# Graph convolution and transformer stack in fp32 on one core: scores inside the left product, attention left undivided, weights centred on chip, context a half later

## The chip, the cores and the metric

One core of a Trainium2 chip runs the whole kernel. The metric is the device time of one execution in microseconds. Every number below is of that core. The engines are TensorE (PE; its weight loads are PEld), VectorE (DVE), ScalarE (ACT), GpSimd (POOL) and SyncE (SP, which only issues DMAs here).

## The reference

The input is x, 64 graphs of 128 nodes with 384 features, and a 0/1 adjacency of 64 x 128 x 128. First comes a graph convolution of two layers, then a residual and a layer norm; then a transformer block (attention and feed-forward) and again residual and norm. The change touches the graph convolution alone:

```python
def layer(h, params):
    wl, b_l, ws, b_s, wr, b_r, g, beta = params
    u = jnp.einsum('bid,bjd->bij', h, h) / temper
    a = jax.nn.softmax(u, axis=-1)
    delta = a * adjacency_matrix
    attn = delta / (jnp.sum(delta, axis=-1, keepdims=True) + 1e-10)
    hl, hs, hr = h @ wl.T + b_l, h @ ws.T + b_s, h @ wr.T + b_r
    ctx = (attn * upper) @ hl + diag_a[..., None] * hs + (attn * lower) @ hr
    o = (ctx - mean) / jnp.sqrt(var + 1e-12) * g + beta     # mean, var of ctx over its 384 features
    return (jax.nn.relu(o), None)
x = _layernorm(x + relu_output_of_layer_2)
```

## The kernel before

The kernel has three phases, one behind the other: graph convolution, attention, feed-forward. Only phase_graph_conv is touched. It works graph by graph: the 128 nodes lie on the partitions, and all weights stay in SBUF. Every fp32 product that needs its accuracy is made of three matmuls in the fp32r format (three_passes): high times high, high times low, low times high, where a "high part" is a rounded copy, made on ScalarE, and a "low part" is the value less its high part, made on VectorE or GpSimd.

The order of the work is written out by hand. A half is one layer of one graph; there are 128 of them (half_no), and they alternate: layer 0 of graph t (called half A in the prediction), then layer 1 of graph t-1 (half B). steps() runs the first seven and the last nine halves as straight code and the rest in a hardware loop of eight halves per turn. Each engine has its own half() with its instructions in the order in which it executes them; they are tied by semaphores, whose counts are the number of the half.

In one half TensorE does (L732 to L771): the left product hl (9 matmuls of 384 columns), in half A the transposes of the other layer's hidden rows (next_transposes), the right product hr, the two transposes of the attention, the self product hs, the scores of the next half in plain fp32 (scores, p_u), and the context product: 6 matmuls, upper attention times hl and lower attention times hr, into one of two banks.

VectorE (L566 to L643) takes the maximum of the scores, multiplies the exponentials by the adjacency with a sum (L593), adds the previous half's context and self part (context_sum, L514), divides (L601, L608, L614, with masks for upper and lower, and L624 for the diagonal), adds the biases of the three products (with_bias, L564), makes the attention's and hr's low parts (L629, L634), the mean and variance of the graph norm (L519 to L534), in half B the low part of the next input and the residual, in half A statistics of the outer norm. ScalarE (L411 to L462) makes the exponentials, the high parts, and applies the norms in two passes each (centre, scale). GpSimd (L342 to L375) raises the variances to -1/2 (L311, L334), makes hl's and the hidden rows' low parts (L357, L235), and multiplies by gain and adds shift for both layers (L323, L328). SyncE loads x, the transposed x, the adjacency and the weights, and stores x1.

## Time and profile before

| | |
|---|---|
| median of 3 runs | 2527.18 us (2523.57 to 2528.53) |
| the profiled execution | 2523.98 us, of which span 2522.3 us |
| mean granted TensorE clock over the span | 0.984 |
| busy share of the span: PE, DVE, ACT, POOL | 96%, 68%, 44%, 43% |
| graph convolution | from the start to about 958 us |
| attention, feed-forward | about 958 to 1680 us, and from there to the end |

The busy shares are means over three phases with different limits, so for a change in one phase they have to be read there: a stretch of time with the busy time of each engine, then the order of the instructions in one pair of halves, and for the two ends of the phase their own rows, as the steady order does not hold there. A matmul's duration in a row is that of its whole way through the array; the time that it takes from the next is the distance between two starts.

### The profile page before, as it was taken

The page shows a single profiled execution, that of the slowest core. Times are in us where ns is not written, and L with a number is a line of the kernel's source. Part 1 is how long each engine was busy: PE and PEld are TensorE (multiplying, and loading weights), DVE is VectorE, ACT ScalarE, POOL GpSimd, SP SyncE. Part 2 cuts the span into 40 slices and gives each one's busy share as a digit, 9 for nine tenths or more (in the row PEclk, how much of TensorE's full clock was granted, in tenths as well). Part 3 has the DMA queues.
Part 4 walks back from the last instruction along what each step waited for, and adds up shares of the span by engine and source line. Part 5 has one row for each costly group of instructions (what it writes and reads, how often), then busy time and mean ns, then how long its engine had stood idle before and what let it go on. Part 6 is the DMA issues. An engine that isn't in the chain of part 4 may idle for free. (4 is left out here: it accounts for less than half of the span.)

```text
span 2522.3 us, 50683 instructions
## 1 busy us (share of the span) xinstructions
PE 2425.0 (96%) x16672; PEld 2205.7 (87%) x16672; DVE 1716.0 (68%) x4566; ACT 1122.2 (44%) x2588; POOL 1089.8 (43%) x1199
## 2 busy tenths in 40 slices
PE   7999999999999995999999999969999999999997
PEld 7999999999999984888888888859999999999997
DVE  7999999999999982555555555553555555555555
ACT  4555555555555552555555555542222222222221
POOL 4666666666666671122222222241343334333344
PEclk9999999999999997999999999989999999999999
DMA  4111111111111112122222122140111111111110
GB/s 153 46 49 42 45 49 45 43 47 45 49 42 45 49 41 82 43 64 64 64 64 64 57 64 68 63 152 13 51 47 53 37 43 52 42 50 37 56 45 25
DMA packets 105574, 138.09 MB, mean 55 GB/s; under 512 B 11505, under 2 KB 102129, under 8 KB 105457
## 3 DMA queue, kind: packets, MB, share of 16 engines
q1 hardware_dynamic: 105456, 136.43, 17.0%
q8 instruction: 85, 1.39, 0.2%
q14 instruction: 33, 0.26, 0.0%
HBM read 98.64 MB, written 37.75 MB: 54 GB/s over the span
## 5 line engine op out<-in xcount | busy, mean ns | idle before, releaser
L1508 ACT ACTIVATE c_hid<-c_p_f,c_b_col 128x512 f32<-128x512 f32 x192 | 132.4, 690 | 509.8 <-PE c_p_f L1647 503.9
L1554 DVE CAST c_hid_hi<-c_hid 128x512 fp32r<-128x512 f32 x192 | 103.8, 541 | 315.0 <-ACT c_hid L1508 315.0
L1664 PE MATMUL c_p_f<-c_w_hi,c_hid_hi 128*128 128x384 f32 x768 | 258.7, 337 | 4.7 <-DVE c_hid_lo L1556 4.7
L1665 PE MATMUL c_p_f<-c_w_lo,c_hid_hi 128*128 128x384 f32 x768 | 258.3, 336 | 0.0
L1666 PE MATMUL c_p_f<-c_w_hi,c_hid_lo 128*128 128x384 f32 x768 | 257.9, 336 | 0.0
L1645 PE MATMUL c_p_f<-c_xT_hi,k_w_hi 128*128 128x512 f32 x576 | 230.6, 400 | 1.2 <-DVE c_xT_lo L1540 1.2
L1647 PE MATMUL c_p_f<-c_xT_hi,k_w_lo 128*128 128x512 f32 x576 | 226.9, 394 | 0.0
L1646 PE MATMUL c_p_f<-c_xT_lo,k_w_hi 128*128 128x512 f32 x576 | 225.5, 391 | 0.0
L1456 POOL TENSOR_TENSOR c_r_rms<-c_mean_sq,k_exponent 128x1 f32<-128x1 f32 x64 | 49.2, 769 | 405.3 <-DVE c_mean_sq L1573 405.3
L1005 POOL TENSOR_TENSOR b_x_bo<-b_x_res,b_rows 128x384 f32<-128x384 f32 x64 | 66.7, 1042 | 315.5 <-DVE b_y L1158 280.6
L1025 ACT ACTIVATE b_prob<-b_prob,b_neg_max 128x128 f32<-128x128 f32 x512 | 163.8, 398 | 46.5 <-DVE b_neg_max L1098 46.4
L1556 DVE TENSOR_TENSOR c_hid_lo<-c_hid,c_hid_hi 128x512 fp32r<-128x512 f32 x192 | 158.2, 824 | 6.6
L1664 PEld LDWEIGHTS c_p_f<-c_w_hi,c_hid_hi 128*128 128x128 f32 x768 | 144.6, 188 | 13.4 <-DVE c_hid_lo L1556 5.8
L311 POOL TENSOR_TENSOR a_rstd<-a_var_eps,k_exponent 128x1 f32<-128x1 f32 x128 | 70.7, 552 | 195.6 <-DVE a_var_eps L529 195.6
L1092 DVE SCALAR_TENSOR_TENSOR b_prob<-b_p_sp,b_adj_in 128x512 f32<-128x512 f32 x128 | 82.4, 685 | 105.7 <-PE b_p_sp L1191 105.7
L1665 PEld LDWEIGHTS c_p_f<-c_w_lo,c_hid_hi 128*128 128x128 f32 x768 | 144.6, 188 | 8.3
L442 ACT ACTIVATE a_hl_hi<-a_hl 128x384 fp32r<-128x384 f32 x128 | 67.3, 526 | 189.0 <-DVE a_hl L564 189.0
L1666 PEld LDWEIGHTS c_p_f<-c_w_hi,c_hid_lo 128*128 128x128 f32 x768 | 144.6, 188 | 0.0
L194 PE MATMUL a_p_hs<-a_w_hi,a_hT_hi 128*128 128x384 f32 x384 | 140.4, 366 | 0.0
L357 POOL TENSOR_TENSOR a_hl_lo<-a_hl,a_hl_hi 128x384 fp32r<-128x384 f32 x128 | 130.8, 1022 | 12.6 <-ACT a_hl_hi L442 12.6
L194 PE MATMUL a_p_hl<-a_w_hi,a_hT_hi 128*128 128x384 f32 x384 | 131.4, 342 | 4.7 <-DVE a_w_lo L223 4.0
L194 PE MATMUL a_p_hr<-a_w_hi,a_hT_hi 128*128 128x384 f32 x384 | 134.1, 349 | 0.0
(205 smaller groups left out, 7544.4 us busy)
## 6 DMA issues: line engine op xcount, KB each, us to landing
x_scratch<-k_x_out SPq DMA_DIRECT2D x128, 192.0 KB, 1.9
c_x_in<-x_scratch SPq DMA_DIRECT2D x32, 768.0 KB, 4.5
k_x_ring<-x_scratch SPq DMA_DIRECT2D x68, 192.0 KB, 2.4
a_xT_in<-in_x_T_dram SPq DMA_DIRECT2D x64, 192.0 KB, 2.5
k_x_ring<-in_x_dram SPq DMA_DIRECT2D x64, 192.0 KB, 2.3
b_x_res<-x_scratch SPq DMA_DIRECT2D x64, 192.0 KB, 2.8
out_dram<-c_o_out SPq DMA_DIRECT2D x64, 192.0 KB, 1.9
a_adj_in<-in_adj_dram SPq DMA_DIRECT2D x64, 64.0 KB, 2.0
```

Source lines behind the costliest of these rows:

```text
L194: eng.matmul(out, a_hi, b_hi, start=start, stop=False)
L357: pool.tensor_tensor(hl_lo[:, :], hl[:, :], hl_hi[:, :].bitcast(F32), ALU.subtract).then_inc(s_hl_lo, 1)
L1025: e = act.activation(prob[n.odd][:, w, t, :], prob[n.odd][:, w, t, :], ACT.Exp, bias=neg_max[n.odd][:, w * T + t:w * T + t + 1])
L1508: act.activation(hid[:, :], p_f1[par][:, :], ACT.Silu, bias=b1_col[:, f:f + 1]).then_inc(s_silu, 1)
L1554: dve.tensor_copy(hid_hi[par][:, :], hid[:, :]).then_inc(s_hid_hi, 1)
L1556: dve.tensor_tensor(hid_lo[par][:, :], hid[:, :], hid_hi[par][:, :].bitcast(F32), ALU.subtract).then_inc(s_hid_lo, 1)
L1645: pe.matmul(p_f1[par][:, :], w1_hi[:, k, c], xT_hi[p][:, k, :], start=(k == 0), stop=False)
L1646: pe.matmul(p_f1[par][:, :], w1_hi[:, k, c], xT_lo[p][:, k, :], start=False, stop=False)
L1647: mm = pe.matmul(p_f1[par][:, :], w1_lo[:, k, c], xT_hi[p][:, k, :], start=False, stop=(k == KC - 1))
L1664: pe.matmul(p_f2[b][:, 0:D], hid_hi[par][:, c], w2_hi[:, f, :], start=(f == 0), stop=False)
L1665: pe.matmul(p_f2[b][:, 0:D], hid_hi[par][:, c], w2_lo[:, f, :], start=False, stop=False)
L1666: mm = pe.matmul(p_f2[b][:, 0:D], hid_lo[par][:, c], w2_hi[:, f, :], start=False, stop=(f == FC - 1))
```

## The change

In words, per part:

- Scores. The high and low parts of the transposed rows are kept beside the left weights in one tensor of 512 columns (wh_hi, wh_lo), so the left product gives hl in columns 0 to 383 and the scores in 384 to 511 (p_lrl). The fp32 score matmuls and p_u are gone.
- Attention. The adjacency is multiplied by three masks (upper, lower, diagonal) once per graph on GpSimd (adjacency_parts); VectorE multiplies the exponentials by two of them with a sum, and by the diagonal with a sum. It is not divided. The weighted row sum (denominator) is put as a 385th column of the context, so that the eps of the norm comes out scaled.
- Centring. The rows of the weights and the biases have their mean over the features taken away on chip at the start (row_means on VectorE, then ScalarE), so the context has mean zero; the graph norm is then a sum of squares on ScalarE (variance), the power on GpSimd, and one scaling (norm). Layer 0's gain and shift are applied behind the transposes on ScalarE (gain_cols), layer 1's stay on GpSimd.
- Order. The context of half n is made in half n+1, between the right and the self product; the hidden transposes in half A are those of the norm of half n-2. The attention's transposes come last in a half.
- Division of work. Bias adds of left and right are one instruction of 768 elements (projections), their high part is one on ScalarE, both low parts are on GpSimd (projection_lo); the hidden rows' low part moves from GpSimd to VectorE. The outer norm is one pass on ScalarE (outer_norm, with shift2 from VectorE), a graph later than before.

```diff
             @block.sync
+                for m in (L, R, SELF):
+                    sp.dma_start(flat(w_raw[m][:, :, :]), w_gcn[0, m]).then_inc(s_wload[m], 16)
...
             @block.gpsimd
+                def adjacency_parts(n, d):
...
+                    pool.tensor_tensor(adj_parts[slot][:, :, :], adj_in[p][:, :].unsqueeze(1).broadcast_to([128, 3, S]),
+                                       masks[:, :, :], ALU.mult).then_inc(s_adj_parts, 1)
...
+                def half(n):
+                    if n.first:
+                        weights_lo(0, SELF)
+                        adjacency_parts(n, 1)
+                        weights_lo(1, L)
                     else:
...
+                        projection_lo(n.no - 1, n.before, s_hl_lo)
+                        if n.norms:
+                            norm_scale(n.no - 2)
+                        projection_lo(n.no - 1, 1 - n.before, s_hr_lo)
+                    if n.layer == 1 and n.norms:
+                        gain_and_shift(n.no - 2, n.batch(-2))
+                    if n.odd:
+                        if n.has_batch(-4):
+                            outer_scale(n.batch(-4))
+                        if n.has_batch(1):
+                            adjacency_parts(n, 1)
+                    if n.static and n.no == 1:
+                        weights_lo(1, R)
+                        weights_lo(1, SELF)
+                        pool.wait_ge(s_rows[1], 16 * 5)
+                    if n.late:
+                        norm_scale(n.no - 1)
...
             @block.scalar
+                    wait(act, s_p_hs, 1 if n.first and d == 1 else n.no)
+                    act.activation(h_hi(0), xT_in[p][:, :, :], ACT.Copy).then_inc(s_hi[0], 1)
...
+                def variance(q, par):
+                    act.wait_ge(s_ctx_s, q + 1)
...
+                    act.activation(square[:, :], ctx_s[par][:, :], ACT.Square, scale=float(D) ** -0.5,
+                                   accum_out=var[:, 0:1]).then_inc(s_var, 1)
...
+                def half(n):
+                    if n.norms:
+                        variance(n.no - 2, n.par)
+                    if not n.first:
+                        attention_hi(n.no - 1)
+                    if n.layer == 1 and n.has_batch(1):
+                        input_hi(n, 1)
+                    if n.norms:
+                        norm(n.no - 2, n.par, n.layer, n.batch(-1 - n.layer))
...
+                    act.activation(expo[:, :], p_lrl[:, 2 * n.layer, D:D + S], ACT.Exp, bias=exp_bias[:, 0:1],
+                                   scale=TEMPER_INV, accum_out=sums[n.par][:, 2:3]).then_inc(s_exp, 1)
+                    if n.layer == 1 and not n.last and n.has_batch(-4):
+                        outer_norm(n.i, n.off - 4)
+                    if n.first:
+                        input_hi(n, 1)
+                        weights_hi(1, L, True)
+                        rows_centred(0)
+                    elif n.layer == 0 and not n.late:
+                        transposed(n, n.batch(-1))
+                    projections_hi(n.no)
+                    if n.static and n.no == 1:
+                        weights_hi(1, R, True)
+                        weights_hi(1, SELF, True)
+                        rows_centred(1)
+                    if n.late:
+                        variance(n.no - 1, 1 - n.par)
+                        norm(n.no - 1, 1 - n.par, 0, n.batch(-1 + n.layer))
+                        transposed(n, n.batch(-1 + n.layer))
...
             @block.vector
+                def row_means(l, m):
...
+                    dve.tensor_reduce(to[:, :], of, AX.X, ALU.add, negate=True).then_inc(s_rsum, 1)
...
+                    dve.scalar_tensor_tensor(out=attn[:, :, :], in0=expo[:, :].unsqueeze(1).broadcast_to([128, 2, S]),
+                                             scalar=1.0, in1=adj_parts[slot][:, 0:2, :], op0=ALU.mult, op1=ALU.mult,
+                                             accum_out=sums[n.par][:, 0:1]).then_inc(s_attn, 1)
...
+                    if not n.first:
+                        projection_self(n.no - 1, n.before)
+                        if shifts:
+                            outer_mean(n.batch(-4))
+                        attention_lo(n.no - 1)
+                        if shifts:
+                            outer_var(n.batch(-4))
+                    scores_max(n)
+                    if n.first:
+                        row_means(0, SELF)
+                        row_means(0, 3)
+                    if n.layer == 1 and n.has_batch(1):
+                        input_lo(n, 1)
+                    if n.odd and n.has_batch(-3):
+                        residual(n.batch(-3), n.off - 3, n.ring_count(-3))
+                    attention(n)
+                    if shifts:
+                        outer_shift(n.batch(-4))
+                    denominator(n)
+                    if n.first:
+                        row_means(1, L)
+                        dve.wait_ge(s_rows_ready[0], 1)
...
+                    projections(n)
+                    if n.first:
+                        input_lo(n, 1)
+                        row_means(1, R)
+                        row_means(1, SELF)
+                        row_means(1, 3)
+                    if n.layer == 0 and not n.first and not n.late:
+                        hidden_lo(n.batch(-1))
+                    if not n.first:
+                        context_sum(n.no - 1, 1 - n.par)
...
+                row_means(0, L)
+                dve.wait_ge(s_hi[0], 1)
+                dve.tensor_tensor(h_lo(0), xT_in[0][:, :, :], h_hi(0).bitcast(F32), ALU.subtract).then_inc(s_lo[0], 1)
+                weights_lo(0, L)
+                row_means(0, R)
+                weights_lo(0, R)
...
             @block.tensor
+                def half(n):
...
+                    product(p_lrl[:, 2 * l, :], l, wh_hi[l][:, :, :], wh_lo[l][:, :, :]).then_inc(s_p_lu, 1)
+                    if l == 0 and not n.first and not n.late:
+                        transposes(n.batch(-1), n.no - 2)
...
+                    product(p_lrl[:, 1, 0:D], l, *(w[l][R - 1][:, :, :] for w in (w_rs_hi, w_rs_lo))).then_inc(s_p_r, 1)
+                    if not n.first:
+                        context(n.no - 1, n.before)
...
+                    product(p_hs[:, 0:D], l, *(w[l][SELF - 1][:, :, :] for w in (w_rs_hi, w_rs_lo))).then_inc(s_p_hs, 1)
+                    pe.wait_ge(s_attn, n.no + 1)
...
+                    for a in (UPPER, LOWER):
                         mm = pe.transpose(p_aT[:, a * 128:(a + 1) * 128], attn[:, a, :], ident[:, :])
                     mm.then_inc(s_aT, 1)
```

In the code of before, a wait and the instructions behind it stand in the same order as in these functions; "late" is half 1 and half 126, where the next half needs the norm of the one just before it.

## Rows read from the trace of the kernel before

**Rows 1.** Windows, 100 to 900 us, busy of each engine, granted clock, DMA.

```profile
100.00:900.00 800.00, 795.91 (x4717) 752.84 (x4717) 744.38 (x2443) 447.35 (x1065) 518.86 (x562) 1.00 0.15 46
```

**Rows 2.** Timeline, TensorE, one pair: start, us, engine, line, operation.

```profile
402.06 0.34 PE L194 MATMUL a_p_hl<-a_w_hi,a_hT_hi 128*128 128x384 f32 x1
...
403.80 0.55 PE L680 MATMUL a_p_T<-k_ident,a_h_nat 128*128 128x128 f32 x3
...
404.10 0.42 PE L194 MATMUL a_p_hr<-a_w_hi,a_hT_hi 128*128 128x384 f32 x1
...
405.86 0.44 PE L745 MATMUL a_p_aT<-k_ident,a_attn 128*128 128x128 f32 x2
...
406.05 0.42 PE L194 MATMUL a_p_hs<-a_w_hi,a_hT_hi 128*128 128x384 f32 x1
...
407.70 0.83 PE L688 MATMUL a_p_u<-a_hT 128*128 128x128 f32 x6
...
408.59 0.41 PE L194 MATMUL a_p_ctx<-a_hl_hi,a_aT_hi 128*128 128x384 f32 x1
...
409.70 0.34 PE L194 MATMUL a_p_hl<-a_w_hi,a_hT_hi 128*128 128x384 f32 x1
...
416.46 0.34 PE L194 MATMUL a_p_hl<-a_w_hi,a_hT_hi 128*128 128x384 f32 x1
```

**Rows 3.** Timeline, TensorE, feed-forward, around nine matmuls of 512 columns.

```profile
1722.47 0.48 PE L1645 MATMUL c_p_f<-c_xT_hi,k_w_hi 128*128 128x512 f32 x1
...
1724.63 0.34 PE L1664 MATMUL c_p_f<-c_w_hi,c_hid_hi 128*128 128x384 f32 x1
```

**Rows 4.** Timeline, GpSimd and VectorE, low parts side by side.

```profile
407.06 1.01 POOL L357 TENSOR_TENSOR a_hl_lo<-a_hl,a_hl_hi 128x384 fp32r<-128x384 f32 x1
...
407.62 0.87 DVE L634 TENSOR_TENSOR a_hr_lo<-a_hr,a_hr_hi 128x384 fp32r<-128x384 f32 x1
...
408.03 1.32 POOL L235 TENSOR_TENSOR a_hT_lo<-a_hT,a_hT_hi 128x384 fp32r<-128x384 f32 x1
```

**Rows 5.** Lines, 100 to 900 us: names, shapes, count, busy, mean ns, idle.

```profile
L564 DVE TENSOR_TENSOR a_hl<-a_p_hl,a_rows 128x384 f32<-128x384 f32 x111 | 58.2, 524 | 0.0
...
L235 DVE TENSOR_TENSOR a_hT_lo<-a_xT_in,a_hT_hi 128x384 fp32r<-128x384 f32 x55 | 30.0, 545 | 0.0
...
L472 ACT ACTIVATE a_normed<-a_normed,a_rstd 128x384 f32<-128x384 f32 x111 | 68.4, 616 | 10.3
...
L311 POOL TENSOR_TENSOR a_rstd<-a_var_eps,k_exponent 128x1 f32<-128x1 f32 x111 | 61.0, 549 | 171.1 <-DVE a_var_eps L529 171.1
...
L442 ACT ACTIVATE a_hl_hi<-a_hl 128x384 fp32r<-128x384 f32 x111 | 58.4, 526 | 154.8 <-DVE a_hl L564 154.8
...
L504 DVE TENSOR_REDUCE a_neg_max<-a_p_u 128x1 f32<-128x128 f32 x111 | 30.4, 274 | 0.0
...
L426 ACT ACTIVATE a_expo<-a_p_u,a_exp_bias 128x128 f32<-128x128 f32 x112 | 41.2, 368 | 117.0 <-DVE a_exp_bias L506 117.0
```

**Rows 6.** Timeline, the head of the graph convolution.

```profile
7.27 1.16 ACT L409 ACTIVATE a_w_hi<-a_w_raw 128x1152 fp32r<-128x1152 f32 x1 [2.45 <-DMA a_w_raw<-in_w_gcn_dram]
...
9.97 0.66 PE L194 MATMUL a_p_hl<-a_w_hi,a_hT_hi 128*128 128x384 f32 x1 [4.00 <-DVE a_w_lo L223]
...
12.99 0.52 PE L194 MATMUL a_p_hr<-a_w_hi,a_hT_hi 128*128 128x384 f32 x1
...
21.43 2.62 POOL L223 TENSOR_TENSOR a_w_lo<-a_w_raw,a_w_hi 128x1152 fp32r<-128x1152 f32 x1 [2.72 <-ACT a_w_hi L409]
...
40.95 0.34 PE L194 MATMUL a_p_hl<-a_w_hi,a_hT_hi 128*128 128x384 f32 x1
```

**Rows 7.** Timeline, TensorE, the tail of the graph convolution.

```profile
921.50 0.34 PE L194 MATMUL a_p_hl<-a_w_hi,a_hT_hi 128*128 128x384 f32 x1
...
939.70 0.69 PE L194 MATMUL a_p_hl<-a_w_hi,a_hT_hi 128*128 128x384 f32 x1
...
958.02 0.87 PE L1216 MATMUL b_p_o<-k_ident,k_x_ring 128*128 128x128 f32 x3 [10.30 <-PEq L238]
```

More of the change, by code:

```diff
@@ L152, in phase_graph_conv @@
[L152 to L165 removed]
+        s_t, s_t_full = sem("s_t"), sem("s_t_full")
+        s_hi = [sem(f"s_hi{l}") for l in range(N_LAYER)]
+        s_lo = [sem(f"s_lo{l}") for l in range(N_LAYER)]
@@ L287, in _ @@
+                adjacency(Half(0, 0, 0), 2)
+                transposed_input(Half(0, 0, 0), 2)
+                loop(sp, half)
                 for t in range(n_batch - RING, n_batch):
-                    store(t, t % RING)
+                    store(t, t)
                     sp.wait_ge(s_y, t + 1)
@@ new lines, in _ @@
+                weights_hi(0, SELF, True)
+                act.wait_ge(s_gain_cols, 16 * 2 * KC)
+                loop(act, half)
+                last_ring = n_batch // RING - 1
+                variance(N_HALF - 2, 0)
+                attention_hi(N_HALF - 1)
+                outer_norm(last_ring, 0)
+                norm(N_HALF - 2, 0, 1, n_batch - 2)
+                outer_norm(last_ring, 1)
+                variance(N_HALF - 1, 1)
+                norm(N_HALF - 1, 1, 1, n_batch - 1)
+                outer_norm(last_ring, 2)
@@ L628, in half, with projection_self, attention_lo @@
+                def projection_self(q, layer):
+                    dve.wait_ge(s_p_hs, q + 1)
+                    wait(dve, s_ctx_s, q)
+                    dve.tensor_tensor(hs[:, :], p_hs[:, 0:D], rows[layer][:, SELF, :], ALU.add).then_inc(s_hs, 1)
+                def attention_lo(q):
                     dve.wait_ge(s_aT_hi, q + 1)
@@ L672, in _, with transposes @@
+                projection_self(N_HALF - 1, 1)
+                attention_lo(N_HALF - 1)
+                outer_statistics(n_batch - 3)
+                context_sum(N_HALF - 1, 1)
+                for b in (n_batch - 2, n_batch - 1):
+                    residual(b, b, 16 * (b // RING + 1))
+                    outer_statistics(b)
             @block.tensor
             def _(pe):
-                def transposes(count):
-                    wait(pe, s_t_full, count - 1)
+                def transposes(b, q):
+                    pe.wait_ge(s_normed, q + 1)
+                    wait(pe, s_t_full, b)
@@ L679, in transposes, with product @@
                     for k in range(KC):
[L680 removed]
+                        mm = pe.transpose(p_T[:, k * 128:(k + 1) * 128], normed[0][:, k * 128:(k + 1) * 128], ident[:, :])
                     mm.then_inc(s_t, 1)
[L683 to L686 removed]
+                def product(out, layer, moving_hi, moving_lo):
                     for k in range(KC):
[L688 to L689 removed]
@@ L761, in half @@
-                    if late:
-                        context_product()
-                        next_transposes()
-                    if first:
-                        input_scores(1, 0, 1)
-                    elif layer == 0:
-                        hidden_scores(q + 1, i * RING + off)
-                    elif not (last or no_next):
-                        input_scores(q + 1, i, off + 1)
-                    if not late:
-                        context_product()
-                steps(pe, half)
+                    if n.late:
+                        transposes(n.batch(-1 + n.layer), n.no - 1)
@@ L776, in phase_attention @@
+                loop(pe, half)
+                context(N_HALF - 1, 1)
 def phase_attention(nc, ident, exponent, x_ring, x2_out, s_x1_in, x1_stores, s_x2_in, s_store, x1, adj, w_split,
```

841 lines of the change are left out of this document (368 added, 473 removed).

## The prediction, made before the changed kernel was seen

> **What bounds the kernel now.** I read the busy time by stage first. From 100 to 900 us, inside the graph convolution that the change touches, TensorE is busy 795.9 of 800 us at a granted clock of 1.00, VectorE 744.4, GpSimd 518.9 and ScalarE 447.4 [rows 1]. So TensorE is the bound there; but VectorE, at 93%, is close behind, and what lies on three other engines has little room. Next the timeline of TensorE over one pair of halves (A, layer 0, then B, layer 1) [rows 2]: 402.06 to 416.46, 14.40 us, nearly all of it products. The two places to see are 403.80, where the transposes of the hidden rows start about 0.15 us after the left product has run out, and 407.70 to 408.59, the fp32 scores. Over the whole stage the rate is the same: left product of half 3 at 40.95 [rows 6], of half 125 at 921.50 [rows 7], so 880.55 us for 61 pairs, 14.43 us each.
>
> **The products of a pair.** Removed: two score products, 0.89 us in half A with the restart of the context behind it [rows 2]. Added: the left product moves 512 columns, not 384. The trace has nine such matmuls behind three transposes in the feed-forward: 1722.47 to 1724.63, 2.16 us [rows 3], the same form as the new left product, which also follows transposes. From the pair's own rows: transposes of the hidden rows 0.30; right product 1.65 behind them (1.76 less a wait of 0.10); six context matmuls 1.11 (408.59 to 409.70), of which 0.08 is the restart after fp32 work, so 1.03; self product 1.65, so 1.57 without that restart; attention transposes 0.16 [rows 2]. Half A is then 2.16 + 0.30 + 1.65 + 1.03 + 1.57 + 0.16 = 6.87, half B without hidden transposes 2.16 + 1.57 + 1.03 + 1.57 + 0.14 = 6.47, together 13.34. If nothing waited, a pair would save 14.43 - 13.34 = 1.09 us, and 61 pairs 66 us.
>
> **What waits next.** The context of half n now runs in half n+1, so everything behind it (context sum, variance, power, norm) has to end before the hidden transposes of half n+2, which stand 2.16 us into half A. I follow that loop; times count from the start of a half. VectorE's joint projection add reads 768 elements: 0.524 for 384 [rows 5] plus 384 more at about 1 ns is 0.92. Its high part on ScalarE is 0.526 [rows 5] plus 0.32, so 0.85. GpSimd takes both low parts now, 1.01 each [rows 4], and the power (0.549 [rows 5]) is queued between them, behind the first; then the norm on ScalarE, 0.616 [rows 5]. With hand-overs (my estimates: 0.1 towards GpSimd, 0.04 elsewhere) the normed rows are there 4.12 us after the projection add of half B begins: 0.96 + 0.95 + 0.97 + 0.58 + 0.66. The variance, which waits for the context sum behind that same add, ends before the first low part and costs nothing.
>
> The projection add stands behind attention, diagonal and denominator, some 0.9 us after attention starts. Half B is 6.47, so the transposes wait (attention start - 3.5) us or not at all. Scores end at 2.35, the maximum takes 0.274 and the exponential 0.368 [rows 5]; with the bias and the accumulator read (my estimate: 0.35) attention can start at 3.35, and there would be no wait. Against it stands one resource. VectorE's subtraction of two SBUF operands takes 0.545 us alone [rows 5] but 0.87 at 407.62, beside GpSimd's low part of 407.06; it ends when that has been done for 0.4 us, so it began at about 407.95, 0.89 after GpSimd. And GpSimd's next, at 408.03, takes 1.32 instead of 1.01 [rows 4]. The later one waits for the earlier, in both directions. The new attention reads exponentials and masked adjacency, both in SBUF, while in half B GpSimd runs two low parts, power, gain and shift, which I place at about -0.5, 0.5, 1.0, 1.95 and 3.0. The input's low part on VectorE (ready at 2.73) waits for the gain until 2.82 and holds the port to 3.22; the shift, queued first, takes it to 4.1; attention starts at 4.1 instead of 3.35, and the wait is 0.55 to 0.6. In half A the residual waits for the second low part, and the diagonal or the denominator for the new masking of the adjacency (1.0 on GpSimd), so that half A's projection add starts near 4.95. That fits into a half stretched to 7.4, and its hidden low part is ready by 6.5. A longer wait lets GpSimd start earlier in B, so the loop damps itself. Bounds: 0 (the attention wins) and 1.1 (every two-input operation of VectorE loses a turn). I take 0.55, from the row that shows this order.
>
> The Trainium skill (SBUF — State Buffer, Who interferes with whom) says that the second to issue fully blocks until the first finishes. The rows show it let in 0.89 us after the start of a 1.01 us instruction; by the page's rule the wait would be about 0.1 longer, and the time 6 to 8 us above mine. It speaks against a change that puts more two-input work of VectorE beside a fuller GpSimd.
>
> The steady part is then 61 x (1.09 - 0.55) = 33 us shorter. VectorE loses two separate adds, the batch statistics of the graph norm and a low part; none of that is worth anything by itself, as TensorE hid it.
>
> **What I cost at nothing, and its cover.** On TensorE the context moves past the self product and the attention transposes; it needs the attention's low part, ready about 1.7 us into the half, and both low parts on GpSimd, about 2.3 (half B) and 3.0 (half A), against its own place at 3.7 and 4.7: covered, by a margin of over a microsecond. ScalarE gets a squared sum and three small hidden-row operations for two passes of the norm; at 56% busy [rows 1] it hides them. SyncE's queue gets a wait of the adjacency load for GpSimd's masking, and x_T behind it waits for the next input's parts; both buffers are wanted two halves later, and a store behind them waits for nothing that is late. If that cover failed, the input's low part would be late in front of a left product, which is a wait of up to a load, some microseconds a pair; nothing in the rows points to it.
>
> **The head.** Here the row means of the weights are new, and they stand in front. Before, the left weights are on the chip at 7.27 and the first product starts at 9.97; half 3 starts at 40.95 [rows 6]. The maximum takes 0.274 for 128 elements and 384-element work 0.54 [rows 5], so a mean over 1152 is about 1.35 + 0.2. Left: landed 6.85 (its load is issued second, not third), mean 8.4, high 10.0, low 11.6, product. The self weights: mean 18.1 behind scores and right weights, centring in place and copy 20.9, low part on GpSimd 2.62 [rows 6] to 23.7. The self product of half 0 then runs at the lower clock level and ends at 27; the next input's high part waits for it, behind it come layer 1's left weights (30.2) and the bias rows (31.7), then projection add and input low part: half 1 starts at 33. Three more means (37.6) stand before the attention's low part; the right and self weights follow projection add 1 on ScalarE (to 47.5, rows 49.1); their low parts on GpSimd (to 50.2) stand before the power of layer 0's first result; norm, transposes, hidden rows, low part: half 2 starts at 54. At the lower clock (left product 9.97 to 12.99, 3.02 instead of 1.59 us [rows 6]) it lasts 8.3, and half 3 starts at 62.4: 21.5 us later than before. Bounds: 16 (all of it at the higher clock, loads early) and 27 (GpSimd's low parts blocked in turn by VectorE). The scattered gain columns are six loads with nothing waiting for them before 11 us; I give them nothing.
>
> **The tail.** Before, half 125 to 127 and on to the next phase: 921.50, 939.70, 958.02 [rows 7], 36.5 us. After: half A 7.4; from half 126 to 127 context, sum, variance, power, norm, transposes, hidden rows and low part end at 11.3 (before: 10.6 behind a 7.6 half); the last half at the lower clock 8.3, its context only after it, and sum, variance, power, norm, gain, shift, residual, statistics and output 12 more: 39.0. That is +2.5, between 0 and +5.
>
> **The sum.** -33 + 21.5 + 2.5 = -9 us. The profiled execution took 2523.98 (span 2522.3, 1.7 around it), the median of three 2527.18; 2524 - 9 = 2515, and with two of the three microseconds by which the median lies higher, 2517.
>
> **The rivals.** (1) No wait at the hidden transposes: attention gets the port before the shift. For it: VectorE as a whole has less to do. Against it: 408.03. 66 saved, 24 paid: -42, 2484. (2) Slower: the port. If masking and gain are themselves prolonged (to 1.32, as at 408.03) and VectorE's attention, diagonal and denominator lose a turn in both halves, the wait at the hidden transposes is 1.1; it decides from 0.70 (1.09 less 24/61). At 1.1 the steady part gains nothing: +24, 2550. (3) Same: the wait lies at 0.62 to 0.78, and the head eats the saving: 2522 to 2532. (4) The head costs half of what I think, as layer 1's means run while TensorE is waiting anyhow, with the wait as forecast: 2506.
>
> **How the numbers follow.** A difference of 0.2%, 5 us, is about what a measurement can tell. No wait 0.26; forecast with its neighbours (wait 0.3 to 0.62, or a cheaper head) 0.28; near balance 0.19; long wait 0.27. Faster: 0.26 + 0.28 = 0.54; same 0.19; slower 0.27. The likeliest single case is the forecast, 2517, by itself 2502 to 2530. The range takes in the no-wait case and most of the long wait: 2483 to 2547. At 0.1 us of wait for 6 us of time, the width is that of the wait's bounds.
>
> **What would show it.** Right: the left product's nine matmuls 2.1 to 2.2 us; pair period 13.8 to 14.0; the hidden transposes waiting about 0.5 us for ScalarE's normed rows; the attention of half B longer than alone by some 0.7; half 3 starting at 60 to 65. Wrong: transposes without a wait, or a wait in front of the context or of the next left product (then another loop is the bound), half 3 before 55, or 512-column matmuls over 0.25 us apart.

## The result and the profile after

| | before | after |
|---|---|---|
| median (4 runs each) | 2526.64 us (2523.57 to 2528.53) | 2567.57 us (2565.90 to 2569.48) |
| ratio | | 1.0167, 95% interval 1.0154 to 1.0180 |
| span, mean granted clock | 2522.3 us, 0.984 | 2565.8 us, 0.970 |
| start of the attention phase | 958.02 | 977.59 |

The change makes the kernel slower by 41 us, or 1.7%; 2517 was forecast, at most 2547. The graph convolution is 19.6 us longer, where -9 was forecast, and 1588.2 instead of 1564.3 us lie behind its end, +23.9, in phases that the change does not touch.

Steady part first. A window of the changed kernel (stretch, busy us of PE, PEld, DVE, ACT, POOL, clock, DMA):

```profile
100.00:900.00 800.00, 777.90 (x4167) 710.06 (x4168) 633.00 (x1770) 471.27 (x1151) 505.90 (x580) 1.00 0.16 48
```

TensorE is no longer full: 777.9 against 795.9 [rows 1], and VectorE fell from 744 to 633. The timeline of TensorE in one half A and into half B, the answer to [rows 2, 3]:

```profile
405.76 0.48 PE L742 MATMUL a_p_lrl<-a_wh_hi 128*128 128x512 f32 x1
...
408.39 0.55 PE L736 MATMUL a_p_T<-k_ident,a_normed 128*128 128x128 f32 x3 [0.28 <-ACT a_normed L467]
408.69 0.42 PE L742 MATMUL a_p_lrl<-a_w_hi,a_wh_hi 128*128 128x384 f32 x1
...
413.12 0.48 PE L742 MATMUL a_p_lrl<-a_wh_hi 128*128 128x512 f32 x1
...
415.27 0.33 PE L742 MATMUL a_p_lrl<-a_w_hi,a_wh_hi 128*128 128x384 f32 x1
```

Nine left-product matmuls, 413.12 to 415.27: 2.15 us. Half A takes 7.36 here, half B 6.53; from half 9 (113.85) to half 121 (892.40) 56 pairs take 13.90 us each. The transposes wait for ScalarE's normed rows, 24.9 us in all between 100 and 900 us. Of these, 7.7 lie in two halves that are not steady (7 and 121, see below); in the 56 pairs it is 17.3 us, 0.31 a pair. GpSimd and VectorE of the changed kernel, in the half B before that half A, answer to [rows 4]:

```profile
401.27 1.02 POOL L344 TENSOR_TENSOR a_o_nat<-a_normed,a_rows 128x384 f32<-128x384 f32 x1
402.02 0.68 DVE L621 TENSOR_TENSOR a_wh_lo<-a_xT_in,a_wh_hi 128x384 fp32r<-128x384 f32 x1
402.37 1.22 POOL L346 TENSOR_TENSOR a_o_nat<-a_o_nat,a_rows 128x384 f32<-128x384 f32 x1
402.66 1.22 DVE L577 SCALAR_TENSOR_TENSOR a_attn<-a_expo,a_adj_parts 128x256 f32<-128x256 f32 x1
404.24 0.96 DVE L598 TENSOR_TENSOR a_hlr<-a_p_lrl,a_rows 128x768 f32<-128x768 f32 x1
```

The input's low part (L621) lies over the end of the gain (L344), the shift (L346) behind it is stretched from 1.02 to 1.22, and the attention (L577) ends at 403.88, 0.29 us after the shift. It is put down with 1.22 us, where the shortest of this trace take 0.41 to 0.43.

Then the places that are not steady. Timeline from the start of half 5 of the changed kernel (76.17), ScalarE, GpSimd and TensorE:

```profile
76.96 0.85 ACT L453 ACTIVATE a_hlr_hi<-a_hlr 128x768 fp32r<-128x768 f32 x1 [3.51 <-DVE a_hlr L598]
77.71 0.69 ACT L513 ACTIVATE k_wq_hi<-a_w_raw 128x256 fp32r<-128x256 f32 x3
78.31 0.51 ACT L460 ACTIVATE a_square<-a_ctx_s 128x385 f32<-128x385 f32 x1
78.48 1.28 POOL L356 TENSOR_TENSOR k_wq_lo<-a_w_raw,k_wq_hi 128x256 fp32r<-128x256 f32 x3 [2.45 <-ACT k_wq_hi L513]
...
79.72 0.99 POOL L325 TENSOR_TENSOR a_hlr_lo<-a_hlr,a_hlr_hi 128x384 fp32r<-128x384 f32 x1
80.67 0.86 POOL L332 TENSOR_TENSOR a_rstd<-a_var,k_exponent 128x1 f32<-128x1 f32 x1
...
81.57 0.62 ACT L467 ACTIVATE a_normed<-a_ctx_s,a_rstd 128x384 f32<-128x384 f32 x1 [2.39 <-POOL a_rstd L332]
82.23 0.50 PEld L736 LDWEIGHTS a_p_T<-k_ident,a_normed 128*128 128x128 f32 x3 [4.17 <-ACT a_normed L467]
82.24 0.90 PE L736 MATMUL a_p_T<-k_ident,a_normed 128*128 128x128 f32 x3 [3.75 <-ACT a_normed L467]
```

This is a piece of the attention's weights, which the graph convolution prepares in passing (pieces_of): high part on ScalarE, low part on GpSimd. GpSimd's piece waits 2.45 us for ScalarE's, which stands behind the projections' high part; behind GpSimd's piece stand the next low part and the power. The transposes wait 3.75 us. In the kernel before, the same four halves take 7.66 to 8.09 us, next to nothing over the others. The pieces are made in halves 3 to 6 and 119 to 126, and it is the halves of layer 0, in which the hidden transposes are due, that grow. Here halves 5, 7, 121 and 123 take 12.11, 12.50, 13.43 and 11.59 us for it, 49.6 together instead of 4 x 7.36, so +20.2.

Head and tail, timeline of TensorE, the answers to [rows 6, 7]:

```profile
11.22 0.77 PE L742 MATMUL a_p_lrl<-a_wh_hi 128*128 128x512 f32 x1 [11.22 <-DVE a_wh_lo L553]
...
33.11 0.80 PE L742 MATMUL a_p_lrl<-a_wh_hi 128*128 128x512 f32 x1 [6.07 <-DVE a_wh_lo L621]
...
62.77 0.48 PE L742 MATMUL a_p_lrl<-a_wh_hi 128*128 128x512 f32 x1
...
930.49 0.48 PE L742 MATMUL a_p_lrl<-a_wh_hi 128*128 128x512 f32 x1
...
951.61 0.79 PE L742 MATMUL a_p_lrl<-a_wh_hi 128*128 128x512 f32 x1 [2.45 <-DVE a_wh_lo L625]
...
965.42 0.66 PE L754 MATMUL a_p_ctx<-a_hlr_hi,a_aT_hi 128*128 128x384 f32 x1 [5.27 <-POOL a_hlr_lo L325]
977.59 0.87 PE L1235 MATMUL b_p_o<-k_ident,k_x_ring 128*128 128x128 f32 x3 [9.92 <-PEq L219]
```

Half 1 starts at 33.11 and half 3 at 62.77. From half 125 to the next phase it is 47.1 us (before 36.5), with 5.27 us in which the last context waits for GpSimd's low parts. GpSimd has a power, gain, shift and another power before them:

```profile
960.04 0.55 POOL L332 TENSOR_TENSOR a_rstd<-a_var,k_exponent 128x1 f32<-128x1 f32 x1 [4.19 <-ACT a_square L460]
961.74 0.99 POOL L344 TENSOR_TENSOR a_o_nat<-a_normed,a_rows 128x384 f32<-128x384 f32 x1 [1.16 <-ACT a_normed L467]
...
964.28 1.96 POOL L325 TENSOR_TENSOR a_hlr_lo<-a_hlr,a_hlr_hi 128x384 fp32r<-128x384 f32 x2
```

Last, the attention phase. At each jump back of its hardware loop TensorE stands still for nothing that the profile shows. One such place before:

```profile
1162.65 0.50 PE L1188 MATMUL b_p_sp<-b_k,b_q 32*128 32x128 f32 x8 [2.12 <-issue]
```

The same place after:

```profile
1183.30 0.50 PE L1207 MATMUL b_p_sp<-b_k,b_q 32*128 32x128 f32 x7 [3.03 <-issue]
1186.06 0.57 PE L1207 MATMUL b_p_sp<-b_k,b_q 32*128 32x128 f32 x1 [2.26 <-issue]
```

The waits of TensorE from 1050 to 1600 us (total, times, longest), before:

```profile
PE b_p_sp L1188 <- issue: 8.1, 4, 2.3
```

and after:

```profile
PE b_p_sp L1207 <- issue: 20.7, 8, 3.0
```

Two stalls a turn instead of one, with seven matmuls between them. The mean granted clock is lower too. The same four turns, from the first stall on, before:

```profile
1160.50:1503.50 343.00, 334.87 (x3500) 290.52 (x3500) 190.63 (x384) 190.17 (x472) 82.65 (x96) 0.99 0.21 62
```

and after:

```profile
1180.30:1545.00 364.70, 344.05 (x3520) 297.59 (x3524) 191.21 (x385) 190.27 (x472) 82.38 (x96) 0.95 0.20 60
```

They are 21.7 us longer, nearly all of the 23.9. The rest, about 2 us, lies in the feed-forward (844.6 us from its first product to the end, before 842.5), which takes 842.5 to 847.3 us in the traces of either kernel's variants, so this part is within their scatter.

### The profile page after: what moved, and what is told of

Its sections match the earlier page's. It is cut to its first block and busy times, and to the rows that moved or that the text cites. A ratio compares the mean times of both kernels' runs of the same rounds, so it can differ in the third digit from the quotient of the medians.

```text
span 2565.8 us, 48122 instructions
## 1 busy us (share of the span) xinstructions
PE 2400.7 (94%) x15904; PEld 2150.2 (84%) x15904; DVE 1577.7 (61%) x3751; ACT 1142.1 (45%) x2674; POOL 1066.7 (42%) x1205
## 3 DMA queue, kind: packets, MB, share of 16 engines
q8 instruction: 88, 1.44, 0.2%
## 5 line engine op out<-in xcount | busy, mean ns | idle before, releaser
L325 POOL TENSOR_TENSOR a_hlr_lo<-a_hlr,a_hlr_hi 128x384 fp32r<-128x384 f32 x256 | 260.1, 1017 | 297.0 <-ACT a_hlr_hi L453 297.0
L453 ACT ACTIVATE a_hlr_hi<-a_hlr 128x768 fp32r<-128x768 f32 x128 | 108.5, 847 | 205.1 <-DVE a_hlr L598 193.1
L742 PE MATMUL a_p_lrl<-a_wh_hi 128*128 128x512 f32 x384 | 164.9, 429 | 22.2 <-DVE a_wh_lo L553 11.2
L743 PE MATMUL a_p_lrl<-a_wh_lo,a_wh_hi 128*128 128x512 f32 x384 | 153.6, 400 | 0.0
L744 PE MATMUL a_p_lrl<-a_wh_hi,a_wh_lo 128*128 128x512 f32 x384 | 153.0, 399 | 0.0
L577 DVE SCALAR_TENSOR_TENSOR a_attn<-a_expo,a_adj_parts 128x256 f32<-128x256 f32 x128 | 133.9, 1046 | 14.0 <-ACT a_expo L490 11.7
```

The lines of the kernel that those rows point to most:

```text
L325: pool.tensor_tensor(hlr_lo[:, m, :], hlr[:, m, :], hlr_hi[:, m, :].bitcast(F32), ALU.subtract).then_inc(done, 1)
L742: pe.matmul(out, hi, moving_hi[:, k, :], start=(k == 0), stop=False)
L743: pe.matmul(out, hi, moving_lo[:, k, :], start=False, stop=False)
L744: mm = pe.matmul(out, lo, moving_hi[:, k, :], start=False, stop=(k == KC - 1))
```

## Experiments: the attention's loop, which nobody had touched

TensorE has 1832 instructions in one turn of this loop: 876 matmuls, as many weight loads and 80 others, counted from its records between two jumps, the same in both kernels. One turn of the changed kernel:

```profile
1180.30:1270.90 90.60, 85.34 (x876) 73.96 (x876) 47.71 (x96) 47.56 (x118) 20.60 (x24) 0.96 0.20 59
```

The DMA queue q8, which the page calls "instruction", moved 1.39 MB in 85 packets before and 1.44 MB in 88 after, 16.4 KB each. At each of the two stalls above it has one such packet, here in 1179 to 1181 us and in 1183 to 1185 us:

```profile
q8 instruction: 1, 0.02, 6.1%
q8 instruction: 1, 0.02, 3.2%
```

My theory was that the stall is the load of the code behind a jump, and that the second depends on where the loop lies. The shifts below rest on a count that I had made in the source: 190 instructions fewer ahead of the loop in the changed kernel. That count was wrong. By TensorE's records, with a turn of the graph convolution's loop counted once, the attention's loop has 3729 instructions ahead of it in the changed kernel and 4063 in the kernel before: 334 more, not 190.

The shifts are all this edit, ahead of TensorE's loop, in which two waits make one instruction (66 more records for N = 66). The kernel before ran beside every group of runs, at 2525.6, 2526.4 and 2526.9 us, so differences between these groups hold to about 1 us; beside the three kernels with a single run it took 2529.32.

```diff
+                for _ in range(2 * N):
+                    pe.wait_ge(s_x[0], 16)
                 steps(pe, step)
```

**The kernel before, shifted by 66.**

> The kernel before, with 66 satisfied waits put in front of TensorE's attention loop, so that the loop's code lies 66 instructions later in TensorE's program; nothing else is changed. In the attention loop, which neither kernel's change touches, TensorE of the kernel before stands still once per turn, at the jump back (2.12, 1.52, 2.18 and 2.30 us at 1160.53, 1247.01, 1331.34, 1417.88, released by 'issue'); in the changed kernel it stands still twice per turn, 3.04 and 2.26 us with seven score matmuls between them, and a turn is 91 instead of 86 us. Counted in the program, the loop stands 190 instructions earlier in the changed kernel, which modulo 256 is 66 later. Theory 1, place of the code: the second stall is a second load of instructions, and it appears here too: two stalls per turn, 5.1 us together, the turn 91 us, the total about 22 us more than before, 2549 (2544 to 2554). Theory 2, something that the changed graph convolution leaves behind (buffers, DMA timing, clock) makes the second stall: no second stall here, total 2526 to 2530.

Measured: 2527.69 us, ratio 1.0003 (0.9992 to 1.0014), one stall a turn. A miss: either the theory or the count between the two kernels was wrong. It was the count: by the records 4129 instructions stand ahead of this loop, which is 400 more than in the changed kernel and no multiple of 256.

**The changed kernel, shifted by 190.**

> The changed kernel with 190 satisfied waits in front of TensorE's attention loop, so that the loop lies at the very place in TensorE's program where it lies in the kernel before. Theory 1, place of the code: one stall of 2.1 us per turn as before, turn 86 us, four turns 5.5 us shorter each, total 2567.6 - 22 = 2545 (2541 to 2550). Theory 2, left behind by the graph convolution: two stalls per turn remain, total 2567 to 2574.

Measured: 2554.05 us, 13.5 less than the changed kernel; one stall a turn, 8.6 us in all. That is above my 2541 to 2550, which gave the waits themselves no price: TensorE's first work of the attention comes 21.7 us later (999.30), its first scores 7.3 us later (1027.91 instead of 1020.63), and from there on the loop gives back 20. Place matters.

**Straight code.** TensorE's loop alone is written out.

```diff
-                steps(pe, step)
+                for n in range(-LEAD, n_batch + TAIL):
+                    step(Item(0, n))
```

> The changed kernel with TensorE's attention loop written out as straight code (TensorE alone; the other engines keep their loops). Theory 1, the stalls belong to the jump back and the load of the code behind it: no 'issue' stall between 1180 and 1460; 20.7 us of standing still go, and the slow stretches behind them (about 2.5 us each), so -30 us: 2537 (2533 to 2543). Theory 2, the stalls come from something periodic in the data (loads every eighth graph): they stay, total 2565 to 2570.

Measured: 2534.29 us, -33.3; TensorE has no wait at all between 1050 and 1600 us.

> The kernel before with TensorE's attention loop written out as straight code. In the changed kernel the same edit took the stalls at the jump away (5.2 us a turn with 3 us of slow clock behind them) and 33 us. Here a turn has one stall of 2.03 us in the mean: four of them and the slow stretch behind each, some 1.5 us, go: 2525.5 - 14 = 2512 (2508 to 2517). If the gain were that of a loop that is slower all along, and not of the jump, it would be as large as in the changed kernel, 33 us: 2493.

Measured: 2514.99 us, ratio 0.9952 (0.9935 to 0.9968), -11.4, again no wait. The two differ by 21.9 us: that is what the loop's place costs the changed kernel. With both written out, 1554.1 us lie behind the graph convolution in the changed kernel and 1554.8 in the kernel before: nothing of the 23.9 is left.

**By what rule the place decides.** Here each kernel has one profile and one time.

> The changed kernel with 256 satisfied waits in front of TensorE's attention loop. The shift by 190 took the second stall of a turn away; what is open is by what rule the place decides, as the kernel before shifted by 66, which by my count stands at the same place modulo 256 as the changed kernel, has no second stall. Rule 1, period 256 (and my count is wrong between the two kernels, as other instructions are put in): two stalls per turn stay, 'issue' in the loop about 21 us. Rule 2, period 512: one stall per turn, about 9 us. The total itself rises by the waits (190 of them cost 7 us at the start of the attention): 2575 to 2580 by rule 1, 2555 to 2562 by rule 2.

Measured: eight stalls, 22.1 us, again after seven matmuls; 2582.64 us. A shift by 256 brings the second stall back to its place.

> The changed kernel with 32 satisfied waits in front of TensorE's attention loop. In the changed kernel the second stall comes after seven of the first sixteen score matmuls, 17 instructions into the loop. If a block of instructions ends there, then 32 later in the program the loop starts 15 behind the start of a block, the next block is wanted only some 240 instructions later, and the second stall is gone: one stall, 'issue' about 9 us, total 2544 to 2551. If the second stall is tied to what the code does there and not to a block, it stays: 'issue' 21 us, total 2565 to 2570.

Measured: four stalls, 8.5 us; 2545.99 us, 21.6 less than the changed kernel (one run against a median of four).

> The kernel before with 322 satisfied waits in front of TensorE's attention loop, which puts the loop at the changed kernel's place modulo 512, as I count. Rule 2 (period 512): two stalls per turn, 'issue' in the loop about 21 us, a turn of 91 us. Rule 1 (period 256, with my count between the kernels off): one stall, about 9 us, as for the shift by 66. The 322 waits themselves make the attention start late, by 12 to 20 us.

Measured: four stalls, 7.9 us; 2546.83 us, as the waits make the first scores 22 us late. 322 is 66 and 256, and it behaves like 66: the period of 512 gets no support, and the count between the kernels was off.

> The kernel before with 132 satisfied waits in front of TensorE's attention loop. In the changed kernel the place decides with period 256 (shift by 256: two stalls again, after seven matmuls again; by 32 or 190: one). After the restart behind a jump the next packet of instructions arrives 4 us later in the changed kernel shifted by 190, where by my count the block ends 83 instructions into the loop; 4 us later in the kernel before shifted by 66 and by 322, and 8 to 9 us later in the kernel before itself. So in the kernel before the block ends not 83 but some 149 instructions into the loop, and a shift by 132 should put its end behind the seventh score matmul. Theory 1 (place in blocks of 256): two stalls per turn with seven score matmuls between them, 'issue' in the loop 19 to 22 us, a turn of 91 us, the total 2525 + 22 + 3 for the waits: 2550 (2545 to 2556). Theory 2 (the second stall needs something of the changed kernel besides the place): one stall per turn, 8 to 9 us, total 2526 to 2532.

Measured: 2542.62 us, ratio 1.0068 (1.0051 to 1.0084), one pair of stalls in each turn. Waits of TensorE, 1050 to 1600 us, in this kernel:

```profile
PE b_p_sp L1188 <- issue: 8.6, 4, 2.6
PE b_p_sp L1191 <- issue: 5.3, 4, 2.1
```

The second stall is there, in code that had never had it, behind 30 score matmuls instead of 7, as my place for the block's end was off, and shorter: 5.3 us in four turns, where the second stalls of the changed kernel make 9.2. A turn is 89.2 us (1161.67 to 1429.27, three turns) against 85.8. The time lies between my two ranges (2545 to 2556, 2526 to 2532) and in neither.

With the places from the records, one rule fits all eight. The loop of this kernel has 4195 instructions ahead of it, 466 more than the changed kernel's 3729, and its second stall comes 23 matmuls later, with their weight loads 46 instructions: together 512, twice 256. Counting the three waits at the loop's head, the second stall of the changed kernel lies 17 instructions behind the jump's target. If that is the end of a block and blocks are 256 long, the others follow:

| kernel | instructions ahead of the loop | target to the block's end | second stall |
|---|---|---|---|
| changed; shifted by 256 | 3729; 3985 | 17 | 2.0 to 2.8 us |
| before, shifted by 132 | 4195 | 63 | 0.6 to 2.1 us |
| changed, shifted by 190 | 3919 | 83 | none |
| before, shifted by 66; by 322 | 4129; 4385 | 129 | none |
| before | 4063 | 195 | none |
| changed, shifted by 32 | 3761 | 241 | none |

A period of 128 does not fit: the kernel before would have an end 67 instructions behind the target, close to the 63 of the shifted one, and it has no second stall. So the place decides, in both kernels and both directions. That what is waited for is code is an inference, from the packets at the stalls and from their size: 16.4 KB in 256 instructions is 64 bytes each.

## Experiments: inside the graph convolution

**Order of the weight pieces.** ScalarE's piece moves ahead of its projections_hi.

```diff
+                    for j in pieces_of(n):
+                        act.wait_ge(s_wload[j // KC % 3], 16 * (N_LAYER + 1 + j // (3 * KC)))
...
                     projections_hi(n.no)
...
-                    for j in pieces_of(n):
-                        act.wait_ge(s_wload[j // KC % 3], 16 * (N_LAYER + 1 + j // (3 * KC)))
```

> The changed kernel, with the high part of an attention-weight piece put ahead of the projections' high part in ScalarE's order, not behind it; GpSimd's order is unchanged. In the changed kernel four halves of layer 0 (5, 7, 121, 123) take 12.1, 12.5, 13.4 and 11.6 instead of 7.4 us, and the phase's end from half 125 on takes 47.0 instead of the 39.0 that I forecast. Theory 1, queue order: ScalarE makes the piece only after the projections' high part, GpSimd's low piece waits for it with the next half's low part and the power queued behind it (at 78.48 1.28 us, low part 79.72, power 80.67, norm 81.57, transposes 82.24 after 3.75 us idle). With the high part earlier, GpSimd's piece is done before the next half's work is due: these halves fall to 7.4 to 8.5, the total by about 20, 2548 (2543 to 2553). Theory 2, what costs is the piece itself, its 1.0 to 1.3 us on GpSimd and VectorE held up by it: the halves stay above 10 us, total 2562 to 2568. A loss is possible where ScalarE's piece delays the hidden rows' parts (0.7 us, four halves): +3 at most.

Measured: 2549.98 us, -17.6. The four halves take 8.37, 8.43, 8.20 and 8.42 us with the same work in them, and their transposes wait 1.2 to 1.4 us instead of 3.0 to 3.9. In this kernel GpSimd waits 1.22 us for ScalarE's piece instead of 2.45, and the next half's low part and power are in time:

```profile
84.47 1.70 POOL L356 TENSOR_TENSOR k_wq_lo<-a_w_raw,k_wq_hi 128x256 fp32r<-128x256 f32 x3 [1.22 <-ACT k_wq_hi L504]
84.69 0.85 ACT L453 ACTIVATE a_hlr_hi<-a_hlr 128x768 fp32r<-128x768 f32 x1 [0.31 <-PE a_p_ctx L756]
86.13 1.01 POOL L325 TENSOR_TENSOR a_hlr_lo<-a_hlr,a_hlr_hi 128x384 fp32r<-128x384 f32 x1
87.11 0.54 POOL L332 TENSOR_TENSOR a_rstd<-a_var,k_exponent 128x1 f32<-128x1 f32 x1
```

**The port.** So the prediction calls what VectorE and GpSimd wait for when both read operands in SBUF. The exponentials go to a PSUM bank that nothing uses.

```diff
-        expo = sb("a_expo", [128, S])
+        expo = bank("a_p_expo")[:, 0:S]
```

> The changed kernel with the exponentials written to a free PSUM bank and read from there, so that VectorE's attention and diagonal have one SBUF operand, not two; nothing else is changed. In the changed kernel the attention takes 1.05 us in the mean (0.43 where GpSimd is idle, 1.22 beside its gain and shift), and the hidden transposes wait for ScalarE's normed rows; a pair of halves takes 13.88 us. Theory 1, the wait for GpSimd's port as forecast: the attention falls to 0.45 to 0.55, the wait goes, the pair is 13.35 to 13.45, 61 pairs are 27 to 33 us shorter: 2537 (2533 to 2543). Theory 2, the loop over low part, power and norm is the bound by itself, the port adds little: the pair stays above 13.7, the total above 2556.

Measured: 2531.07 us, -36.5, ratio to the kernel before 1.0020 (1.0010 to 1.0029): more than theory 1 had (2533 to 2543), as it priced the steady pairs alone. Lines, 100 to 900 us, in the changed kernel (mean ns behind the busy time):

```profile
L577 DVE SCALAR_TENSOR_TENSOR a_attn<-a_expo,a_adj_parts 128x256 f32<-128x256 f32 x115 | 123.1, 1070 | 6.0 <-ACT a_expo L490 3.8
L736 PE MATMUL a_p_T<-k_ident,a_normed 128*128 128x128 f32 x174 | 32.0, 293 | 24.9 <-ACT a_normed L467 24.9
```

and with the exponentials in PSUM:

```profile
L577 DVE SCALAR_TENSOR_TENSOR a_attn<-a_p_expo,a_adj_parts 128x256 f32<-128x256 f32 x118 | 49.1, 416 | 6.0 <-ACT a_p_expo L490 4.3
L736 PE MATMUL a_p_T<-k_ident,a_normed 128*128 128x128 f32 x175 | 30.4, 283 | 5.2 <-ACT a_normed L467 5.2
```

The attention falls from 1070 to 416 ns, the wait from 24.9 to 5.2 us (in the steady pairs from 17.3 to 1.4), the pair (halves 9 to 121) from 13.90 to 13.47: 0.43 x 61 = 26 us. The rest came in the four halves with pieces (9.56, 9.72, 11.12, 8.37, together 10.9 less); that VectorE had been held up by GpSimd there too is my reading.

**The centring.** Means over one column, high parts as plain copies, low parts as one plain subtraction, bias rows left alone. This kernel leaves out the centring of weights and biases, so its output is another.

```diff
-                    dve.tensor_reduce(to[:, :], of, AX.X, ALU.add, negate=True)
+                    dve.tensor_reduce(to[:, :], of[:, :, 0:1], AX.X, ALU.add, negate=True)
...
-                        e = act.activation(of if in_place else hi[:, k, :], of, ACT.Identity,
-                                           bias=neg_row_mean[l][m][:, k:k + 1])
...
+                    e = act.activation(hi, w_raw[m][:, :, :], ACT.Copy)
```

> The changed kernel without the centring at the start: the weights' means are taken over one column, the weights' high parts are one plain copy per matrix, the bias rows are left as they are (this leaves out the centring of weights and biases). Theory 1, the head's 21.8 us (half 3 at 62.8 instead of 40.95) are the row means and the in-place centring ahead of half 1 and half 2: half 3 starts at 44 to 48, the total falls by 15 to 19, 2550 (2547 to 2554). Theory 2, the head's price is the new order (contexts and norms a half later, low parts on GpSimd, more loads at the start): half 3 stays at 55 or later, total above 2559.

Measured: 2560.88 us, -6.7. Half 1 starts at 24.86 instead of 33.11, half 3 at 53.21 instead of 62.77, the attention at 969.59 instead of 977.59. Neither theory holds alone: of the 21.8 us by which half 3 is late, some 10 are the centring (9.6 here; in the other traces of the changed head half 3 starts at 63.4 to 64.4), and about 12 stay. I put those down to the new order, in which the first hidden rows need a context, a norm and low parts that stand behind the start's other work; no run takes that apart.

**All together.** Straight code, the piece's order, the exponentials in PSUM, and at the phase's end:

```diff
                 norm_scale(N_HALF - 2)
-                gain_and_shift(N_HALF - 2, n_batch - 2)
                 outer_scale(n_batch - 3)
                 projection_lo(N_HALF - 1, 1, s_hl_lo)
                 projection_lo(N_HALF - 1, 0, s_hr_lo)
+                gain_and_shift(N_HALF - 2, n_batch - 2)
```

> The changed kernel with four edits: TensorE's attention loop as straight code (-33 measured), ScalarE's weight piece ahead of the projections' high part (-18 measured), the exponentials in PSUM (-30 by theory), and, at the end of the graph convolution, GpSimd's low parts of the last half ahead of the gain and shift of the half before (-3 by estimate: they wait for 1.9 us of other work). If they add up: 2567.6 - 84 = 2484 (2477 to 2492), below both kernels and below the kernel before with straight code. If the port theory fails: about 2513.

Measured: 2488.59 us, ratio to the kernel before 0.9844 (0.9828 to 0.9861), and 26.4 less than the kernel before with straight code. It is the fastest of all. 79 of the 84 us came; the orders and the port mend the same four halves, now 7.19, 7.40, 7.06 and 6.96. The tail is 43.6 instead of 47.1, and in it the last context waits 3.49 us for its low parts instead of 5.27.

## Why the prediction was wrong

It went by the profiled execution: 2515, against 2567.85. The 52.9 us between them, by its own terms:

- **Products.** Right in kind, a little too small: left product 2.15 us (2.16 forecast), half B 6.53 (6.47). With the exponentials in PSUM a pair takes 13.47, of which the transposes wait 0.02, so the products make 13.45, not 13.34; over 61 pairs that is 7 us.
- **What waits next, the port.** Right in mechanism and place: the normed rows are late for the hidden transposes, and the attention is held until the shift is nearly through. It lengthens a pair by 13.90 - 13.47 = 0.43 us (0.55 forecast), of which 0.31 is seen as idle time. That the pair came out at 13.90, where 13.34 + 0.55 = 13.89 was forecast, is luck in part: products 0.11 too small and a wait 0.12 too long cancel. The steady term was -33, and is 61 x (14.43 - 13.90) = -32. The Trainium skill (SBUF — State Buffer, Who interferes with whom) has an instruction of VectorE with two inputs in SBUF contend with GpSimd, and the second to issue wait until the first finishes; the run with one operand in PSUM agrees, as the attention lost 0.65 of its 1.07 us there.
- **What I cost at nothing.** Here the first step failed. The list of covered work named TensorE's context, ScalarE's norm and SyncE's waits, and left out the pieces of the attention's weights, which I had not followed into the new queues: ScalarE's piece behind the joint high part, GpSimd's ahead of two low parts and a power that are now critical. +20.2 us in four halves. The order alone is worth 17.6 (hi_first). Rival 2 had a longer wait between the same two engines, but a steady one at the port; it did not happen so.
- **The head.** +21.5 forecast, 21.8 measured, half 1 at 33.1 and half 3 at 62.8 as forecast (33, 62.4). But its reading as row means and centring is only half right: they are some 10 us of it, so the number is right in part by luck.
- **The tail.** Mis-sized: 39.0 forecast, 47.1 measured, outside my 0 to +5. Half 125 has a piece (8.48), half 127 comes 12.6 after half 126 (11.3), and then the step "the last half, its context only after it" left out that the context's low parts on GpSimd stand behind gain and shift of the half before (5.27 us idle at 965.42). +8.1. Moving them ahead took 1.8 of the 5.27 away, as another power still stands in front.
- **Everything behind the phase.** The second step that failed, and the largest: the sum ended with the tail, and took the attention and the feed-forward over from the trace of before. +23.9, of which 12.6 are more standing still (20.7 - 8.1) and most of the rest goes with the slower clock (0.95 instead of 0.99 in the four turns). The one stall a turn was in the trace of before, and I had not looked there.

20.2 + 8.1 + 23.9 + 1 (pair and head) = 53 us. (The pieces cost 1 us before as well.) Without the two failed steps and the tail's error the forecast would have stood; no rival contained them, and the range, made from the port's wait alone, was too narrow at the upper end.

## What to carry to other kernels

Follow every instruction of the queues that are reordered, the rare ones too: a piece of 1.3 us that was free in one order cost 4 to 6 us each time in the other, when it stood ahead of what had become critical. When a change alters the number of instructions, look at the jumps of every later hardware loop: waits put down to "issue" at a jump back are a price that moves with the code, and writing the loop out on the engine that is the bound took it away in both kernels; a shift by some instructions took away the second stall of a turn, not the first. Where two engines wait for each other over SBUF operands, one operand in a free PSUM bank can be worth more than a new schedule.

## What was not expected of the hardware

- A jump back in this loop of 1832 instructions costs TensorE 1.5 to 2.6 us where the next block's end is 63 instructions off or more; in the changed kernel it was 2.8 to 3.0, and a second stall of 2.0 to 2.7 us followed 17 instructions behind the jump's target. The place decides, with period 256. The loops of 741 (graph convolution before, 628 after) and of 1103 instructions (feed-forward) show no stall at their jumps, and the "instruction" queue q8 of the kernel before moved nothing from 150 to 850 and from 1900 to 2400 us, but 34 packets from 1165 to 1505, some nine a turn. The size from which a loop is loaded anew lies between 1103 and 1832 here. The Trainium skill (Runtime: NRT & Kernel Launch, Instruction fetch mechanics) says that code comes in blocks of 256 instructions (16 KiB), and that a taken branch waits for its target where that is not among the two blocks loaded. The 16.4 KB packets and the period agree; the jumps of the loops of 741 and 1103 instructions, three blocks and more, did not wait. The page gives TensorE room for 2048 instructions, in which a loop of 1832 would find place; here it is loaded anew each turn.
- The stalls cost more than they last: 12.6 us more of standing still came with 21.7 us more of time in four turns, as the mean granted clock fell from 0.99 to 0.95. It is at its lower level, 1.2 GHz, for some microseconds behind the stalls: a window from 1187 to 1191 us of the changed kernel has 0.50.
- Satisfied waits are not free in number: 190 such instructions at TensorE made its first work of the attention 21.7 us later, 256 made it 30.7 and, in the kernel before, 322 made it 36.6, so 0.11 to 0.12 us each. At 190 the first scores were only 7.3 us late, so most of it was hidden there.
